# First input turned ahead of the keys' projection, ternary comparisons in the sixth quad, and a stage's root ahead of two others

**Profiler page.** One profiled execution on the slowest core, in us unless ns is written; L12 is line 12 of the kernel. 1 busy time (PEld: TensorE's weight loads), 2 busy tenths in 40 slices (PEclk: granted clock), 3 DMA queues, 4 the chain that ended last, 5 costly groups with the idle time before them and its releaser, 6 DMA issues.

```text
span 229.8 us, 7226 instructions
## 1 busy us (share of the span) xinstructions
PE 215.8 (94%) x2778; PEld 153.5 (67%) x2778; DVE 176.3 (77%) x466; ACT 150.6 (66%) x252; POOL 54.7 (24%) x64
## 2 busy tenths in 40 slices
PE   7999999999999999999999998788989899999994
PEld 7775565565565565575565565455678789999994
DVE  7588787878887877878787867888695787788572
ACT  6314786587667776767668764666699838776640
POOL 7459601201020120120120000094200521012232
PEclk9999999999999999999999999999999999999999
DMA  6445362142133023212210211000000011111013
GB/s 157 123 113 154 91 196 51 48 138 49 39 101 89 23 73 97 51 46 77 51 54 34 46 42 52 3 4 0 3 3 0 1 48 46 47 46 45 3 47 91
DMA packets 19372, 13.69 MB, mean 60 GB/s; under 512 B 2944, under 2 KB 17176, under 8 KB 19352
## 3 DMA queue, kind: packets, MB, share of 16 engines
q1 hardware_dynamic: 18616, 12.77, 19.6%
q10 hardware_dynamic: 736, 0.66, 1.1%
HBM read 4.88 MB, written 2.10 MB: 30 GB/s over the span
## 4 chain that ended last, share of the span: by engine, by line
PE 75%; DVE 16%; issue 5%; POOL 1%; ACT 1%; DVEq 0%; POOLq 0%; ACTq 0%
PE ps_o L693 13%; PE ps_k L672 10%; PE ps_q L664 10%; PE ps_q L887 9%; DVE neg_max L943 6%; PE ps_q L621 4%; PE ps_o L700 4%; PE ps_p L656 3%; PE ps_p L651 3%; PE ps_o L872 3%; PE ps_k L787 2%; PE ps_k L788 2%; PE ps_p L648 2%; PE ps_k L685 2%; PE ps_p L644 2%
## 5 line engine op out<-in xcount | busy, mean ns | idle before, releaser
L559 ACT ACTIVATE probs<-ps_k,exp_bias_quad 120x1024 f32<-120x1024 f32 x64 | 68.5, 1112 | 36.0 <-PE ps_k L685 36.0
L943 DVE TENSOR_REDUCE neg_max<-ps_q 128x8 bf16<-128x960 f32 x62 | 71.6, 1155 | 18.1 <-PE ps_q L664 17.6
L693 PE MATMUL ps_o<-probs,v_blocks 120*32 120x128 f32 x1024 | 34.6, 276 | 4.0 <-DVE att L955 4.0
L693 PEld LDWEIGHTS ps_o<-probs,v_blocks 120*32 120x32 f32 x1024 | 26.0, 109 | 17.7 <-DVE att L955 16.1
L672 PE MATMUL ps_k<-q_diag,k_all 32*120 32x512 f32 x256 | 36.3, 636 | 0.0
L664 PE MATMUL ps_q<-k_rows,q_pairs 64*128 64x480 f32 x124 | 29.9, 478 | 1.1 <-DVE neg_max L943 0.8
L887 PE MATMUL ps_q<-wd_t,act_h 128*128 128x128 f32 x224 | 27.9, 278 | 0.9 <-DVE xs L1190 0.9
L887 PEld LDWEIGHTS ps_q<-wd_t,act_h 128*128 128x128 f32 x224 | 26.2, 192 | 1.1 <-ACT act_h L594 1.1
L685 PEld LDWEIGHTS ps_k<-max_rows,row_of 4*120 4x120 bf16 x512 | 13.1, 128 | 16.4 <-issue 12.9
L594 ACT ACTIVATE act_h<-ps_k 128x512 f32<-128x512 f32 x32 | 16.5, 604 | 9.0 <-PE ps_k L788 9.0
L393 POOL TENSOR_TENSOR rstd<-var_eps,minus_half 128x4 f32<-128x4 f32 x8 | 8.2, 1029 | 54.0 <-DVE var_eps L932 54.0
(11 more groups left out here) (144 smaller groups left out, 338.7 us busy)
## 6 DMA issues: line engine op xcount, KB each, us to landing
xs<-in_x SPq DMA_DIRECT2D x8, 256.0 KB, 3.4
context_in<-in_ctx SPq DMA_DIRECT2D x8, 240.0 KB, 3.8
k_rows<-k_all SPq DMA_DIRECT2D x64, 30.0 KB, 2.1
q_diag<-q_all SPq DMA_DIRECT2D x29, 64.0 KB, 1.9
q_pairs<-q_all SPq DMA_DIRECT2D x14, 128.0 KB
out<-xs SPq DMA_DIRECT2D x7, 256.0 KB, 2.3
q_pairs<-q_all ACTq DMA_DIRECT2D x2, 128.0 KB
wu_raw<-in_L_ffn_w_up SPq DMA_DIRECT2D x1, 256.0 KB, 3.3
```

The costliest lines, as they stand in the source:

```text
L559: act.activation(probs[b % 2][:, 2 * u:2 * u + 2].rearrange("p r n s -> p (r n s)"), ps_k[0:KV, u * 1024:(u + 1) * 1024], ACT.Exp, bias=ex ...
L693: mm = pe.matmul(ps_o[32 * j:32 * j + 32, u * S:(u + 1) * S], v_blocks[par][:, b, h, :], probs[b % 2][:, h // R, h % R, :], start=(a == 0) ...
L943: dve.tensor_reduce(neg_max[b % 2][:, 2 * u:2 * u + 2, 0:R], banks.rearrange("p (r c) -> p r c", r=2)[:, :, 0:R * KV] .rearrange("p r (n k ...
```

**Timings so far.**

| what | value |
|---|---|
| median of 3 runs | 231.01 us (230.8 to 231.23) |
| profiled execution, its own time | 231.58 us |
| its span in the profile | 229.8 us |
| TensorE matmuls busy | 215.8 us (94% of the span) |
| VectorE busy | 176.3 us (77%) |
| ScalarE busy | 150.6 us (66%) |
| GpSimd busy | 54.7 us (24%) |
| chain that ended last, by engine | PE 75%, DVE 16%, issue 5%, POOL 1%, ACT 1% |
| landing of a spread-keys DMA after its issue, median | 2.1 us |

**Task.**

```python
x = x + tanh(g_xattn[0]) * attention(layernorm(x), context, context, mask, Wq, bq, Wk, bk, Wv, bv)
x = x + tanh(g_ffn[0]) * ffn(layernorm(x), w_up, w_down)

def ternary_linear(x, w):                     # x (32, 128, d)
    alpha = mean(abs(w))
    w_t = sign(w) * (abs(w) > 0.5 * alpha)
    rms = sqrt(sum(x * x, axis=-1, keepdims=True)) / sqrt(d)
    return einsum('bsd,fd->bsf', x / (rms + 1e-8), w_t)

def ffn(x, w_up, w_down):                     # w_up (512, 128), w_down (128, 512)
    return ternary_linear(gelu(ternary_linear(x, w_up)), w_down)
```

**Patch.** The first input is turned before the keys' projection, with the turning of two weight matrices moved behind the context's. The sum over the absolute weights, the thresholds and the comparisons move to the last batch of the sixth quad, and the rest of the ternary work one to two batches ahead. GpSimd takes the first stage's root before the last segment's roots, and VectorE makes the scales of that segment after the first stage. Some loops are written out for this.

```diff
@@ -249,7 +249,7 @@
 
 
         early_query = (1, 2)
-        first_tasks = ((CT, 0, ps_p[:]), (KP, 0, k_bank[1]), (XT, 0, k_bank[0]), (QP, 0, k_bank[3]),
+        first_tasks = ((CT, 0, ps_p[:]), (XT, 0, k_bank[0]), (KP, 0, k_bank[1]), (QP, 0, k_bank[3]),
                        (VP, 0, k_bank[2]), (CT, 1, k_bank[0]), (XT, 1, k_bank[1]), (KP, 1, ps_p[:]))
 
         by_vector = ((XT, 0), (CT, 1), (XT, 1))
@@ -454,8 +454,6 @@
 
             quads_deep(pool, step)
 
-            roots(2)
-
             def stage(k, par, ahead):
                 q = 2 * k + par
                 pool.wait_ge(meansq_ok, MEANSQ0 + q + 1)
@@ -463,7 +461,12 @@
                 pool.wait_ge(rms_ok, q + 1)
                 pool.tensor_tensor(rms_eps[:], rms[:], eps[:], ALU.add).then_inc(rmse_ok, 1)
 
-            quads(pool, stage)
+            stage(0, 0, 2)
+            roots(2)
+            stage(0, 1, 2)
+            with pool.Fori(1, QUADS // 2) as it:
+                for par in range(2):
+                    stage(it, par, 2)
 
         @block.scalar
         def _(act):
@@ -506,14 +509,15 @@
 
             weights_out(1, 1)
             for task, q, bank in first_tasks:
+                if (task, q) == (XT, 0):
+                    weights_out(0, 2)
                 if (task, q) == (KP, 0):
                     act.wait_ge(bias_ps, 1)
                     act.activation(qk_bias[:], k_bank[3][:, 0:2], ACT.Copy).then_inc(bias_ok, 1)
-                    weights_out(0, 2)
                     act.wait_ge(bias_ok, 1)
                 if (task, q) not in by_vector:
                     evacuate(task, q, q, bank)
-                if (task, q) == (XT, 0):
+                if (task, q) == (KP, 0):
                     act.wait_ge(ld_gates, 32)
                     act.activation(tanh_g[:], gates[:], ACT.Tanh).then_inc(tanh_ok, 1)
                     act.wait_ge(wt_ps, 3)
@@ -566,10 +570,10 @@
                         evacuate(QP, q + 2, par, ps_p[:])
                     if more and late == 2:
                         evacuate(KP, q + 2, par, ps_p[:])
-                    if ahead == 0 and b == 0:
+                    if ahead == 1 and b == 3:
                         act.wait_ge(ternt_ps, 1)
                         act.activation(wu_t[:], ps_p[:], ACT.Copy).then_inc(ternt_ok, 1)
-                    if ahead == 0 and b == 1:
+                    if ahead == 0 and b == 0:
                         act.wait_ge(ternt_ps, 2)
                         act.activation(wd_t[:].rearrange("p c d -> p (c d)"), ps_p[:], ACT.Copy, scale=tanh_g[:, 1:2]) \
                             .then_inc(ternt_ok, 1)
@@ -629,8 +633,6 @@
 
             turn_raw(1)
             warm_up(5)
-            turn_raw(0)
-            turn_raw(2)
 
             def prepare(task, q, k, par, bank):
                 if task == XT:
@@ -702,12 +704,13 @@
 
             for task, q, bank in first_tasks:
 
-                if (task, q) == (KP, 0):
+                if (task, q) == (XT, 0):
+                    turn_raw(0)
+                    turn_raw(2)
                     pe.wait_ge(ld_qk_bias, 32)
                     pe.wait_ge(ident_d_ok, 1)
                     pe.matmul(k_bank[3][:, 0:2], ident_d[:], qk_bias_raw[:], start=True, stop=True).then_inc(bias_ps, 1)
-                    pe.wait_ge(wt_ok, 1)
-                elif (task, q) == (XT, 0):
+                    warm_up(3)
                     pe.wait_ge(wt_ok, 2)
                 elif (task, q) == (QP, 0):
                     pe.wait_ge(bias_ok, 1)
@@ -720,8 +723,6 @@
                     pe.wait_ge(k_ok, 1)
                     warm_up(2)
                 prepare(task, q, 0, q, bank)
-                if (task, q) == (CT, 0):
-                    warm_up(3)
             warm_up(6)
 
             def first_of_quad(npar, times):
@@ -801,7 +802,7 @@
                     pe.wait_ge(k_ok, q + 1)
                 prepare(task, q, k, par, ps_p[:])
 
-            def step(k, par, ahead):
+            def step(k, par, ahead, last_tasks=False):
                 q = 2 * k + par
                 for b in range(NB):
                     t = NB * q + b
@@ -820,17 +821,17 @@
                         if b == 1:
                             first_of_quad(pars[3], k + par + 1)
                         by_query((b + 3) % NB, pars[3], 0)
-                    if ahead == 1 and b == 0:
+                    if last_tasks and b == 3:
                         pe.wait_ge(o_ok, t + 1)
                         pe.wait_ge(abs_ok, 2)
                         pe.matmul(abs_total, ones[:], abs_sum[:], start=True, stop=True).then_inc(abs_ps, 1)
                     turn_back(t)
                     if b in before_products and ahead >= 2:
                         next_task(before_products[b], q + 2, k + 1, par)
-                    if ahead == 1 and b == 3:
+                    if ahead == 1 and b == 2:
                         pe.wait_ge(v_ok, QUADS)
                         turn_weights(0)
-                    if ahead == 0 and b == 0:
+                    if ahead == 1 and b == 3:
                         pe.wait_ge(ternt_ok, 1)
                         turn_weights(1)
                     if ahead == 0 and b == 1:
@@ -863,7 +864,13 @@
                         pe.wait_ge(max_ok, PAIRS * (t + 3) + 1)
                         by_query((b + 3) % NB, pars[3], 1)
 
-            quads(pe, step)
+            with pe.Fori(0, QUADS // 2 - 2) as it:
+                for par in range(2):
+                    step(it, par, 2)
+            step(QUADS // 2 - 2, 0, 2)
+            step(QUADS // 2 - 2, 1, 2, True)
+            step(QUADS // 2 - 1, 0, 1)
+            step(QUADS // 2 - 1, 1, 0)
 
             def sum_squares(q, par):
                 pe.wait_ge(sqsum_ok, SUM0 + q + 1)
@@ -1085,7 +1092,7 @@
                 q = 2 * k + par
                 for b in range(NB):
                     t = NB * q + b
-                    if ahead == 1 and b == 0:
+                    if ahead == 2 and b == 3:
 
                         dve.wait_ge(t_ps, t + 1)
                         thresholds()
@@ -1120,13 +1127,13 @@
                         normalise(q + 3, (0, 1))
                     if ahead == 2 and b < 2:
                         weight_sum(b)
+                    if ahead == 2 and b == 3:
+                        weights_below()
                     if ahead == 1 and b == 0:
-                        weights_below()
+                        ternary_weights(0)
                     if ahead == 1 and b == 1:
                         moments_of(0)
                     if ahead == 1 and b == 2:
-                        ternary_weights(0)
-                    if ahead == 1 and b == 3:
                         ternary_weights(1)
                     if ahead == 0 and b == 0:
                         norm(0, (2, 3))
@@ -1172,9 +1179,6 @@
             low_part(2, 0)
             mean_squares(0)
             next_norm(3)
-            scales_of(2)
-            dve.wait_ge(scale2_ok, 3)
-
             def stage(k, par, ahead):
                 q = 2 * k + par
                 if ahead == 1:
@@ -1200,7 +1204,14 @@
                 if ahead >= 4:
                     next_norm(q + 4)
 
-            quads_deep(dve, stage)
+            stage(0, 0, 4)
+            scales_of(2)
+            dve.wait_ge(scale2_ok, 3)
+            stage(0, 1, 4)
+            for par in range(2):
+                stage(1, par, 4)
+            for last in range(4):
+                stage(QUADS // 2 - 2 + last // 2, last % 2, 3 - last)
 
 
 _INS = ["x", "ctx_1024", "mask_Bx1x1xS2_ik0", "g_xattn", "g_ffn", "L0_xattn_Wq", "L0_xattn_bq", "L0_xattn_Wk",
```

**Forecast.** The prediction gave three places each its own limit: start (second half of the spread keys), ternary weights (TensorE equally on the chain), first stage (VectorE's wait for a root). 231.0 - 0.6 - 0 - 0.9 = 229.5 us, range 228.6 to 230.6.

**After the run.** Change in run time: -0.5%.

The kernel after takes 229.75 us (median of four runs; 229.49 to 229.8) against 231.06 us before (the three runs of the table above and one more beside after): a ratio of 0.995, with a 95% interval of 0.9933 to 0.9967, or 1.3 us (0.8 to 1.5) less. The profiled execution after took 229.8 us with a span of 228.0 us. The spans differ by 1.8 us, more than the medians; the profiled execution before was a long one for its kernel (231.58 us against the median of 231.06), and the experiments show where its start was late.

The account below looks back on a forecast made before the run.

Parts of the forecast that it names:

- The stage: Feed-forward's first stage: its root first is ready about 1.0 us earlier, ending TensorE's 0.86 us wait; 0.9 us gained.
- The ternary weights: Sixth to eighth quad: moved sum, thresholds and comparisons are paid earlier, ternary work leaves the eighth quad; nearly cancels, 0.
- The start: Up to the third maximum: input turned first brings queries about 1.0 us earlier, keys about 0.1 us later; 0.6 us gained.
- the second half of the spread keys: At the start: the third maximum needs this DMA, issue ending at 16.53, landing about 18.7, against a product begun at 19.21.

**Why the prediction was right in the sum and wrong in a term.**

**The main cause.** The 1.3 us come mainly from the first stage of the feed-forward: GpSimd takes that stage's root ahead of two roots of about 1.0 us each that nobody needs yet, so VectorE can free the banks earlier and TensorE's second down product no longer stands idle. With this part alone the kernel took 229.43 us against 230.77 us, a ratio of 0.9942, where the whole change has 0.995. The other two parts alone have ratios of 0.9997 (ternary weights) and 1.0009 (start), neither clear of noise.

**The stage, forecast 0.9 us: right mechanism, too small.** The forecast took only the 0.86 us that TensorE stood idle ahead of the down product, and held the rest of the stage to be TensorE back to back. It was not: in the trace of before the next product, the sum of squares at 186.12, waited 0.33 us for VectorE's additions. After, the down product gained 1.02 us on the attention's end, and the sum of squares another 0.38 us: VectorE's additions came 1.77 us earlier, the down product only 1.39 us, and that second wait was gone. The sum is 1.40 us in the trace, and 1.3 us (0.9 to 1.8) in the times of this part alone. Written-out loops shorten VectorE's step from the root to the division as well (0.21 us in place of 0.45 us); all written-out loops with the old order of the roots are worth 0.2 us, not clear of noise, so the order of the roots is the main cause. How much it gives without those loops was not run.

**The ternary weights, forecast 0: right.** The forecast let the moves cancel: what the sixth quad pays, later quads no longer pay. The trace shows it in steps. The sixth quad's last batch loses 0.35 us to the sum and the thresholds; the comparisons take the place that these left, and that stretch grows no longer; and the eighth quad's first batch gets 0.35 us back, where VectorE's last ternary pass stood. Moved along a chain that is full on both sides, this work cost the same.

**The start, forecast 0.6 us: wrong.** With the input turned first the queries come earlier, and the forecast asked what then holds up the third of VectorE's first maxima over the scores. The step that failed is its choice: the second half of the spread keys, landing at about 18.7 us. They did land about there: the product that needs them started at 18.69. But VectorE's row of three maxima, 3.30 us, had by then been fixed by its first, which needs the masked rows, and their DMA is issued behind four key DMAs and landed at 16.96. The queries' projection came 0.9 us earlier than in the profile of before, and TensorE then stood 0.94 us. With the masked rows issued first, the kernel after took 228.98 us, a ratio of 0.9918 to the kernel before, and that wait was gone; in the kernel before, with its old order, the same edit left the first score product 6.16 us behind the queries' projection, where it had stood.

A second fault lies under the first: the base of the estimate was a single profile. The old start follows the moment at which TensorE's early passes become faster, and five executions with it put the first exponential between 21.58 and 22.72 us; the profile read for the forecast was the latest of the five. Against their mean of 21.97 us the two executions of the capped new start, at 22.61 and 22.31 us, are later, which fits the 1.0009 of the start alone. So the 0.6 us were counted from a late execution. That this lateness explains the missing gain fits these profiles, one of each kernel; it was not tested further.

The total came out at 229.75 us against the forecast of 229.5 us because a term that was 0.5 us too small (the stage) and one that was at least 0.6 us too large (the start) nearly cancelled: that the sum came so close is luck.

**What to carry to other kernels.**

When a small operation sits on the path between two engines, look at what the slow engine between them takes first: two roots of 1.0 us, not needed before the eighth quad, cost more than both other parts were worth. Follow every wait that the earlier start dissolves, not only the first. Before an early task is credited, list all that its consumer waits for, each DMA with its place in the queue, and don't take a start-up time from one profile.

**What the runs showed of the hardware.**

TensorE's early passes of one and the same code took different times from execution to execution. Ten warm-up passes and what ran with them took 2.34, 2.13, 2.05, 1.72 and 1.32 us in the five profiles with the old order. In before these ten took 0.21 us a pass (2.13 us for 10 by the chain) and the six behind them about 0.11 us (0.67 us by the chain), a ratio of two as between the levels of 1.2 and 2.4 GHz; the engine had been running passes since 1.54 us, and the granted clock of the profile stands at full speed in both stretches. By the starts of the single passes the change came at about 4.5 us in the earliest of the five profiles and at about 7.5 us in the latest: there the four turning passes at 7.03 still took 0.92 us, where the same four took 0.57 us with the stage alone. The Trainium skill, "TensorE: Matmul & The Clock Gate", section "What you observe", says that the change of speed comes up to half a microsecond earlier or later from run to run; these traces agree that it shifts, but by more, 3 us between the earliest and the latest.

The new start seems to make the kernel steadier, which was not expected. With it the queries' projection starts at 9.98 to 10.04 us in all three profiles, though the warm-up group took 2.34, 1.86 and 2.30 us in them; with the old order it starts between 9.82 and 10.96. The times go with it, though some come from few runs: 229.49 to 229.8 us for after (4 runs), 228.87 to 229.09 us with the masked rows first (6) and 230.9 to 231.27 us with the start alone, but for one of its 12 runs at 231.54; against 230.23 to 231.49 us for the kernel before (30) and 228.9 to 230.01 us with the stage alone (7). With the masked rows first the new start reaches in every run about what the stage alone, on the old start, reached in its best (228.9 us, its first exponential at 21.58 against 21.60).

One DMA of 30 KB, the masked rows' spread, took 3.58 us from its issue to its landing in after, where the median of the key DMAs of that size is 2.1 us; why it was so slow was not tried.
